# Norm products of a nearest-neighbour search, two at a time on a quarter of the array each

**Profile.** One profiled execution on the slowest core, in us unless ns is written; L12 is line 12 of the kernel. 1 busy time (PEld: TensorE's weight loads), 2 busy tenths in 40 slices (PEclk: granted clock), 3 DMA queues, 4 the chain that ended last, 5 costly groups with the idle time before them and its releaser, 6 DMA issues.

```text
span 3051.0 us, 34144 instructions
## 1 busy us (share of the span) xinstructions
PE 2662.6 (87%) x10186; PEld 1768.5 (58%) x10280; DVE 2625.8 (86%) x2093; ACT 1418.6 (46%) x2642; POOL 1356.2 (44%) x849
## 2 busy tenths in 40 slices
PE   4555678999978888799999999999948999999997
PEld 3322234444455666566666666666627878778875
DVE  5678776675389999789999999999989999999998
ACT  2100000101145566444444444444447888788886
POOL 0000000000154455324444444444437889888997
PEclk8667889999989999899999999999979999999999
DMA  9889887786457888701111111111129999999996
GB/s 410 361 349 422 358 352 334 308 354 275 165 208 262 303 306 301 276 24 42 41 40 39 39 39 39 42 42 39 39 93 356 396 394 398 397 403 401 403 396 251
DMA packets 139427, 739.43 MB, mean 242 GB/s; under 512 B 18129, under 2 KB 59218, under 8 KB 75602
## 3 DMA queue, kind: packets, MB, share of 16 engines
q1 hardware_dynamic: 108242, 679.65, 56.4%
q0 software_dynamic: 20480, 50.36, 5.2%
q10 hardware_dynamic: 10624, 8.39, 0.8%
HBM read 721.55 MB, written 16.78 MB: 242 GB/s over the span
## 4 chain that ended last, share of the span: by engine, by line
PE 63%; DVE 15%; DMA 12%; issue 5%; POOL 3%; ACT 2%; SPq 0%; DVEq 0%; POOLq 0%; ACTq 0%; PEldq 0%
PE ps L562 24%; PE ps L417 15%; DMA ring<-at 12%; PE ps L461 11%; PE ps L564 7%; DVE a_lo L847 5%; DVE quarter_part L1019 4%; PE ps L439 4%; PE ps L529 1%; POOL diag L1244 1%; DVE rsum L886 1%; POOL U L1244 1%; DVE U L1092 1%; ACT quarter_part L741 1%; POOL dn L1164 0%
## 5 line engine op out<-in xcount | busy, mean ns | idle before, releaser
L562 PE MATMUL ps<-z_hi,zst 128*128 128x512 f32 x2048 | 877.4, 487 | 9.6 <-DVEq L926 9.6
L461 PE MATMUL ps<-quarter_part,q_hi 128*128 128x512 f32 x2048 | 637.7, 393 | 74.3 <-DVE q_lo L1074 52.7
L828 DVE TENSOR_TENSOR sums<-sums,ring 128x2048 f32<-128x2048 f32 x224 | 503.3, 2288 | 201.3 <-SPq L284 201.3
L417 PE MATMUL ps<-ring,ystage 128*128 (+1 forms) x1152 | 525.5, 619 | 146.3 <-SPq L284 117.2
L1019 DVE TENSOR_TENSOR quarter_part<-ring,quarter_part 128x2048 fp32r<-128x2048 f32 x256 | 597.7, 2374 | 36.5 <-ACT quarter_part L741 24.6
L741 ACT ACTIVATE quarter_part<-ring 128x2048 fp32r<-128x2048 f32 x256 | 490.0, 1918 | 143.5 <-DMA ring<-at 107.9
L715 ACT ACTIVATE ystage<-ps 128x512 f32<-128x512 f32 x512 | 305.3, 597 | 504.6 <-PE ps L564 447.3
L417 PEld LDWEIGHTS ps<-ring,ystage 128*128 128x128 f32 x1152 | 227.9, 199 | 435.4 <-issue 391.3
L461 PEld LDWEIGHTS ps<-quarter_part,q_hi 128*128 128x128 f32 x2048 | 384.5, 189 | 162.7 <-issue 78.5
L562 PEld LDWEIGHTS ps<-z_hi,zst 128*128 128x128 f32 x2048 | 398.3, 194 | 56.2 <-DVEq L926 10.0
L562 PE MATMUL ps<-z_lo,zst 128*128 128x512 f32 x1024 | 402.2, 393 | 0.0
(11 more groups left out here) (124 smaller groups left out, 3022.2 us busy)
## 6 DMA issues: line engine op xcount, KB each, us to landing
ring<-at SPq DMA_DIRECT2D x368, 1024.0 KB, 7.7
ring<-at SPq DMA_DIRECT2D x128, 2048.0 KB, 9.6
U<-xt SPq DMA_DIRECT2D x2, 2048.0 KB, 9.6
xw_dram<-diag ACTq DMA_DIRECT2D x16, 256.0 KB, 10.2
z_dram<-part ACTq DMA_DIRECT2D x8, 512.0 KB, 5.4
Y<-xw_dram SPq DMA_DIRECT2D x1, 4096.0 KB, 16.4
ztmp<-z_dram SPq DMA_DIRECT2D x64, 64.0 KB, 1.8
q_dram<-Y SPq DMA_DIRECT2D x8, 512.0 KB, 5.8
```

The costliest lines, as they stand in the source:

```text
L417: mm = pe.matmul(ps[:, (row % 2) * 2 + c, :], ystage[:, b // HB, b % HB, :], ring[:, n % RING, b, c * CH:(c + 1) * CH], start=False, stop= ...
L461: mm = pe.matmul(ps[:, pair + c, :], w[:, j * BS + 2 * k + b, :], quarter_part[:, a, b, c * CH:(c + 1) * CH], start=(j + k + b == 0 and a ...
L562: pe.matmul(ps[:, pair + c, :], zst[:, q % 2, w, :], v[:, cols], start=(t == 0), stop=False)
L828: dve.tensor_tensor(sums[:, t], sums[:, t], quarters[t], ALU.add).then_inc(summed, 1)
```

**Starting point.**

| what | value |
|---|---|
| time, median of 3 runs | 3055.46 us (3051.04 to 3062.18) |
| profiled execution, own time | 3052.84 us |
| profiled execution, span of the trace | 3051.0 us |
| busy share of the span: TensorE, VectorE | 87%, 86% |
| busy share of the span: ScalarE, GpSimd | 46%, 44% |
| 1500 to 1900 us (search): TensorE busy | 400.00 of 400 us, granted clock 1.00 |
| 1500 to 1900 us (search): VectorE busy | 389.86 of 400 us |

**Task.**

```python
def _lap_mul(A, x):
    d = 1.0 / jnp.sqrt(jnp.sum(A, axis=-1))
    return d[:, None] * (A @ (d[:, None] * x))
z = _lap_mul(A, x) @ W1 + b1
z = jax.nn.leaky_relu(z, negative_slope=0.1)
sq = jnp.sum(z * z, axis=-1)
d2 = sq[:, None] + sq[None, :] - 2.0 * (z @ z.T)
S = jnp.exp(-jnp.sqrt(jnp.maximum(d2, 0.0) + 1e-10) / 2.0)
order = jnp.argsort(-S, axis=-1)
ranks = jnp.argsort(order, axis=-1)
S = jnp.where(ranks < 4, S, 0.0)
out = _lap_mul(S + A, x) @ W2 + b2
return _layernorm(x + out)
```

**Modification.** The three parts of a norm, which lay in partitions 0, 64 and 96 of `sqp`, now lie in partitions 0 to 2 and again in 32 to 34. A pair of banks starts with its two norm products, one over partitions 0 to 31 and one over 32 to 63, and the six products of `z` follow. `split` works over all partitions, with a column of `keep` that says which partitions subtract the part before. GpSimd fills `negsel` and `keep` at the start.

```diff
+        keep = sb("keep", [P, 2])
...
-                        for c in range(2):
-                            cols = slice((2 * cc + c) * CH, (2 * cc + c + 1) * CH)
+                        chunks = [slice((2 * cc + c) * CH, (2 * cc + c + 1) * CH) for c in range(2)]
+
+                        for c, cols in enumerate(chunks):
+                            rows32 = slice(c * HP // 2, (c + 1) * HP // 2)
+                            pe.matmul(ps[:, pair + c, :], negsel[rows32, :], sqp[rows32, cols], start=True, stop=False)
+                        for c, cols in enumerate(chunks):
                             for t, (w, v) in enumerate(((0, z_hi), (0, z_lo), (1, z_hi))):
-                                pe.matmul(ps[:, pair + c, :], zst[:, q % 2, w, :], v[:, cols],
-                                          start=(t == 0), stop=False)
-                            mm = pe.matmul(ps[:, pair + c, :], negsel[:, :], sqp[:, cols], start=False, stop=True)
+                                mm = pe.matmul(ps[:, pair + c, :], zst[:, q % 2, w, :], v[:, cols],
+                                               start=False, stop=(t == 2))
                         mm.then_inc(scores_done, 1)
...
-                for t, p0 in enumerate((64, 96)):
+                for t in range(2):
                     dve.wait_ge(split_step, f * SPLIT_OPS + (2 * t + 1))
-                    dve.tensor_tensor(resid[p0:P, :], sq[p0:P, :] if t == 0 else resid[p0:P, :],
-                                      sqp[p0:P, cols], ALU.subtract).then_inc(split_step, 1)
+                    plain(dve)
+                    dve.scalar_tensor_tensor(out=resid[:, :], in0=sqp[:, cols], scalar=keep[:, t:t + 1],
+                                             in1=sq if t == 0 else resid[:, :], op0=ALU.mult, op1=ALU.add
+                                             ).then_inc(split_step, 1)
                     dve.wait_ge(split_step, f * SPLIT_OPS + (2 * t + 2))
                     plain(dve)
-                    dve.tensor_copy(sqp[p0:P, cols], resid[p0:P, :]).then_inc(split_step, 1)
+                    dve.tensor_copy(sqp[:, cols], resid[:, :]).then_inc(split_step, 1)
...
-            for t, p0 in enumerate((0, 64, 96)):
-                pool.wait_ge(neg_step, t + 1)
-                pool.memset(negsel[p0:p0 + 1, :], -1.0).then_inc(neg_step, 1)
-            pool.wait_ge(neg_step, 4)
+            pool.memset(keep[:, :], 0.0).then_inc(neg_step, 1)
+            pool.wait_ge(neg_step, 2)
+            for t in range(2):
+                p0 = t * HP // 2
+                pool.memset(negsel[p0:p0 + 3, :], -1.0).then_inc(neg_step, 1)
+                pool.memset(keep[p0:p0 + 3, :], -1.0).then_inc(neg_step, 1)
+            pool.wait_ge(neg_step, 6)
+            for t in range(2):
+                p0 = t * HP // 2
+                for c in range(2):
+                    pool.memset(keep[p0:p0 + 1 + c, c:c + 1], 0.0).then_inc(neg_step, 1)
+            pool.wait_ge(neg_step, 10)
```

**Estimate beforehand.** It took VectorE's 14.77 us round as the bound in the search. Ten pairs ahead of the first maximum give 10 x 0.23 = 2.3 us, so 3055.5 - 2.3, about 3053 us, range 3043 to 3099.

**After the run.** Change in run time: +0.92%.

The changed kernel takes 3084.47 us (median of 5 runs, 3081.47 to 3100.45) against 3057.35 us for the kernel before (median of 5). The ratio is 1.0092, with a 95% interval of 1.0058 to 1.0127: slower by 27 us, where about 3053 us and no measurable change were forecast.

The account below looks back on a forecast made before the run.

Parts of the forecast that it names:

- TensorE and VectorE are nearly level in the search: Search, per block of 128 queries: TensorE takes 14.8 us for eight pairs of banks, VectorE's round 14.77 us.
- if they overlap, a pair loses one slot of 0.23 us: Norm products on TensorE in the search: two side by side save 0.23 us a pair, 512 x 0.23 = 118 us in all.
- the likeliest case: Whole kernel: time within 0.3% of before, about 3053 us; chance 0.56.
- The way to slower that the forecast named: TensorE in the search: array switches empty it twice per pair, a pair grows by 0.09 us, about 3099 us; slower chance 0.30.
- hardly any of TensorE's time can reach the end: Search: of 118 us of TensorE time nearly none reaches the end; 2.3 us gained at the start of the search.
- VectorE's floor: Search: VectorE cannot go faster, and its round stays at 14.77 us.
- back to back: VectorE's round in the search: no gaps but for 0.22 us behind its own small copy.
- about 7 us of it, not 2: VectorE in the search: only about 2 us of idle time are left for a faster TensorE to remove.
- Order, `split` and the constants: `split` keeps five VectorE instructions over as many columns, counted as nothing; small GpSimd fills also nothing; order has no term.

**Why the prediction of no change was wrong.**

The main cause of the measured 27 us is that TensorE loses time at each change between the full array and the quarter array. Two changes per pair of banks (1024 nodes, two norm products and six others) cost 0.27 to 0.29 us, the overlap of the two norm products gives back 0.21 to 0.23 us, about one slot (the 0.23 us that a product takes in an even stream), and the pair grows from 1.85 to 1.91 us. With the norm products on the whole array and all else as changed, the kernel took 3051.95 us against 3054.39 for the one before (ratio 0.9983, 0.996 to 1.0005); the quarter array alone makes the loss.

Point by point:

- That TensorE and VectorE are nearly level in the search held, and this decided it: with no slack on TensorE, a pair that is 0.06 us longer costs 512 x 0.06 = 31 us, and 27 were measured. VectorE's round of one block, eight pairs, went from a mean of 14.79 to 15.22 us, which over 63 rounds is the 27 us.
- The forecast's "if they overlap, a pair loses one slot of 0.23 us" is the step that failed. The overlap is there: with both norm products on one quarter, where they must run in turn, a pair took 2.12 us and the kernel 3197.99 us. But a slot won by overlap was counted as the whole change to the pair, and in the likeliest case nothing was set against it for entering and leaving the quarter array.
- The way to slower that the forecast named was the quarter array emptying TensorE twice a pair. That TensorE loses time twice a pair is what happened; that it is empty then is not shown. The loss was sized at 0.16 us per change, 0.32 a pair, and 46 us in all; the runs show 0.27 to 0.29 a pair, about 0.09 on entering and 0.19 on leaving the quarter array, and 27 us. It was given 0.30 as a chance, less than no change. The Trainium skill, "TensorEngine Tiling (Array Packing)", section "Tiling Modes", says that a change of the tiling mode drains the engine. The traces fit this: each time the array size changes, the next product starts 0.31 to 0.33 us after the one before it instead of 0.23, and after the return one more step of 0.33 us follows. Whether the array has to be empty or only the load is held back, these runs don't tell apart.
- The weight loads show where the gap lies. Before, the next full weights began to load as the norm product began; after, 0.31 us later. The norm weights came late already before, 0.24 us after the last full product began, and now 0.31 us.
- That hardly any of TensorE's time can reach the end held in kind, but VectorE's floor was taken too high. Leaving the norm products out altogether won 7 us (ratio 0.9968, 0.9943 to 0.9993) and brought VectorE's round from 14.77 to 14.60 us. The 0.17 us between them was a wait for TensorE that no bracket showed, inside a row of four merged folds that took 2.64 us where four need 2.46:

```profile
1511.12 2.64 DVE L934 TENSOR_TENSOR ring<-ps,ystage 128x512 f32<-128x512 f32 x4
```

- So VectorE was not back to back, and TensorE already set the pace. Not every round hides as much: from the first to the last MAX8 the search took 931.6 us before and 924.7 us without norm products, so that about 7 us of it, not 2, were within reach.
- Order, `split` and the constants were counted as nothing. Together they cost nothing that can be measured (ratio 0.9983 with the norm products on the whole array), and on quarters the order makes no difference: norm products there at the end of the pair cost the same (ratio 1.0077, 1.0045 to 1.0109). The last `split` takes 5.80 us instead of 5.44, and the search starts 1.05 us later.

**What to carry to other kernels.**

Two small products side by side on parts of the array save one slot; going into that array size and back costs more than one slot here (0.29 against 0.23 us), so here such products pay only in larger groups (1.745 us a pair on TensorE with four of them per visit, 1.85 without visits), and only if the larger group does not have to wait for more buffers at once (3230.46 us when it did). When two engines are level, price what a change adds to either of them before asking what it removes: the one that loses its last slack sets the time. And read a merged row by its duration: a group of four that takes 2.64 us where four take 2.46 elsewhere hides a wait.

**What the hardware showed that was not expected.**

Going back to the full array costs about twice what leaving it does. By the starts, the step to the norm products is 0.32 us, 0.09 more than a slot; the two steps behind them, 0.32 us to the first full product and 0.33 us from there to the second, are 0.19 more than two slots. That the return is spread over two steps is not shown. By start plus duration, where the ends are modelled, the first full product ends 0.43 us after the norm products and the second 0.23 us after the first. Before the change the starts at this place were uneven too, 0.04 and 0.42 us, and nothing was lost over both.

The two changes cost nearly the same with one round of norm products on the quarters or two: where two pairs had their four norm products together, 14 slots of 0.23 us and 0.27 us make the 3.49 us of the two pairs.
